# Feed-forwards as one sequence of 16 tiles, and the drain of the second int8 attention, in a four-block transformer kernel

**Profiler page.** The page is one execution under the profiler, slowest core; times in us unless marked ns, Lnnn a source line. Parts: engine busy times, 40 slices in busy tenths (PEclk is TensorE's granted clock), DMA queues, the critical chain, the costliest instruction groups (busy, mean ns, idle before and its releaser), DMA issues.

```text
span 1010.7 us, 23625 instructions
## 1 busy us (share of the span) xinstructions
PE 863.8 (85%) x8576; PEld 527.4 (52%) x8576; DVE 734.2 (73%) x1592; ACT 627.8 (62%) x1551; POOL 554.4 (55%) x1069
## 2 busy tenths in 40 slices
PE   5988888875555887998998799999888889999996
PEld 2344444443433554554765455655555557676765
DVE  4688888878775654566657576767647787999986
ACT  0789999958885313554355446565546467686875
POOL 2578888866563422764444555566434354647433
PEclk9689999975555989999999999999999999999998
DMA  9500000000000000000000001000000000000000
GB/s 268 163 2 1 1 0 1 2 1 1 1 1 0 1 1 1 1 3 2 1 1 3 14 25 25 22 24 23 3 2 3 1 2 1 2 6 7 7 7 22
DMA packets 23580, 16.48 MB, mean 16 GB/s; under 512 B 8745, under 2 KB 20401, under 8 KB 23345
## 3 DMA queue, kind: packets, MB, share of 16 engines
q1 hardware_dynamic: 23472, 15.06, 5.2%
HBM read 10.85 MB, written 1.05 MB: 12 GB/s over the span
## 4 chain that ended last, share of the span: by engine, by line
PE 51%; DVE 20%; POOL 10%; ACT 8%; issue 7%; SPq 1%; DMA 1%; POOLq 0%; DVEq 0%; ACTq 0%
POOL sb_E L2316 8%; PE ps_context L798 5%; ACT sb_E L1266 5%; PE ps_context L801 3%; PE ps_scores L874 3%; DVE sb_inv_den L1806 2%; PE ps_scores L898 2%; PE ps_turned L712 2%; PE ps_scores L751 2%; PE ps_scores L791 2%; PE ps_turned L1166 2%; PE ps_turned L1168 2%; PE ps_turned L1167 2%; PE ps_turned L1104 2%; DVE sb_neg_half L1774 2%
## 5 line engine op out<-in xcount | busy, mean ns | idle before, releaser
L1266 ACT ACTIVATE sb_E<-ps_scores,sb_neg_max,sb_score_scale 128x256 f32<-128x256 f32 (+1 forms) x384 | 191.0, 513 | 20.7 <-DVE sb_neg_max L1567 14.7
L2316 POOL TENSOR_SCALAR sb_E<-sb_E,sb_inv_sum 128x256 f16<-128x256 f32 x256 | 124.3, 486 | 29.9 <-DVE sb_inv_sum L1603 10.7
L1519 ACT ACTIVATE sb_E<-ps_scores,sb_ff_bias 128x512 f32<-128x512 f32 x128 | 88.2, 691 | 45.1 <-PE ps_scores L1145 41.6
L1774 DVE TENSOR_REDUCE sb_neg_half<-ps_scores 128x16 f32<-128x1024 f32 x48 | 58.6, 1222 | 67.1 <-PE ps_scores L874 67.1
L1586 DVE TENSOR_REDUCE sb_neg_quad<-ps_scores 128x2 f32<-128x512 f32 (+1 forms) x96 | 64.3, 684 | 42.4 <-PE ps_scores L753 30.3
L712 PE MATMUL ps_turned<-sb_ident 128*128 128x512 f16 x262 | 78.1, 419 | 9.7 <-DVE sb_ident_b L2183 9.7
L1294 ACT ACTIVATE sb_E<-ps_scores 128x512 f32<-128x512 f32 x96 | 57.0, 598 | 46.4 <-PE ps_scores L793 45.2
L1391 ACT ACTIVATE sb_E<-ps_scores 128x1024 f32<-128x1024 f32 x48 | 49.2, 1024 | 54.3 <-PE ps_scores L906 54.3
L1562 DVE TENSOR_REDUCE sb_neg_raw<-ps_scores 128x4 f32<-128x1024 f32 x64 | 77.6, 1212 | 5.5 <-PE ps_scores L684 5.4
L1266 ACT ACTIVATION_READ_ACCUMULATOR sb_E<-ps_scores,sb_neg_max,sb_score_scale 128x1 f32 x384 | 78.6, 205 | 0.0
L2251 POOL TENSOR_SCALAR sb_veps<-sb_mv 128x2 f32<-128x2 f32 x72 | 20.1, 279 | 104.0 <-DVE sb_mv L1544 100.6
(11 more groups left out here) (302 smaller groups left out, 2568.3 us busy)
## 6 DMA issues: line engine op xcount, KB each, us to landing
sb_moe_up<-in_moe_up SPq DMA_DIRECT2D x1, 2048.0 KB
sb_KS<-sb_qk_parts SPq DMA_DIRECT2D x96, 16.0 KB, 1.8
sb_QS<-sb_qk_parts SPq DMA_DIRECT2D x96, 16.0 KB, 1.8
sb_rows<-in_rows SPq DMA_DIRECT2D x1, 1216.0 KB, 7.2
out_x<-sb_raw_context SPq DMA_DIRECT2D x8, 128.0 KB, 1.9
sb_X<-in_x SPq DMA_DIRECT2D x1, 768.0 KB, 9.2
sb_square<-in_square SPq DMA_DIRECT2D x1, 768.0 KB, 10.7
sb_ctxT<-in_ctxT SPq DMA_DIRECT2D x1, 512.0 KB, 11.1
```

The source lines that it names most:

```text
L1266: last = act.activation(E[:, ring, head], SC[t % 2][:, head], ACT.Exp, bias=neg_max[:, ring, h:h + 1], scale=scale, accum_out=row_sum[:, r ...
L1519: last = act.activation(U_full[:, n % RING, :], banks[n % 4], ACT.Gelu, bias=bias, scale=1 / WEIGHT_SCALE)
L1774: dve.tensor_reduce(neg_half[:, n % 2, :, :, :].rearrange("p x i g -> p (x i g)"), SC[0][:, :].rearrange("p (h k) -> p h k", k=CTX), AX.X, ...
L2316: last = pool.tensor_scalar(E16[:, ring, SEQ * h:SEQ * h + SEQ], E[:, ring, SEQ * h:SEQ * h + SEQ], inv_sum[:, ring, h:h + 1], HALF, ALU.m ...
```

**Old kernel.**

- time, median of 3 runs: 1007.96 us (1006.08 to 1011.53)
- profiled execution: 1012.56 us, span 1010.7 us
- busy, share of the span: PE 85%, DVE 73%, ACT 62%, POOL 55%
- mean granted TensorE clock: 0.919
- chain of waits, by engine: PE 51%, DVE 20%, POOL 10%, ACT 8%, issue 7%

**Computes.**

```python
def L0(x, context):                                # quantised block
    h1 = _ln(x); x = _attn(h1, h1, ...) + x        # a1: int8 self-attention
    h2 = _ln(x); x = _attn(h2, context, ...) + x   # a2: int8 attention on the context
    h3 = _ln(x)
    hg = h3 @ ff_w1 + ff_b1                        # f0: 128 -> 2 x 512
    a, g = jnp.split(hg, 2, axis=-1)
    return a * gelu(g) @ ff_w2 + ff_b2 + x
def L1(x, context, xa_mask):
    x = x + attention(_ln(x), _ln(context), xa_mask)                       # x1
    return x + gelu(_ln(x) @ fc1_w + fc1_b) @ fc2_w + fc2_b                # f1: 128 -> 512
def L2(x, context):
    return _ln(attention(x, context) + x)                                  # x2
def L3(x, context):                                # sa (causal), ca, moe (8 experts)
    ...
```

**Modification.**

- Both feed-forwards run as a sequence of 16 tiles: the down matmuls stay two tiles behind the up matmuls, across the chunks too. U becomes a ring of three buffers and hT a ring of two (in free parts of KBD). Chunks after the second are turned after tile 2 of the chunk before. Statistics, inverse deviations and norms of a chunk are placed about a chunk earlier, and the take of a chunk's sum into X stands in tile 1 of the next.
- The set-up of x1 and x2 is spread over other tiles, and the stacked biases are scaled and copied by GpSimd in place of VectorE. The steps of x1 and x2 that are interleaved with f0 and f1 stand at other tiles.
- In a2 the output product (G) runs one step later, beside V and not beside T, TAIL is one a2 step longer, and passes 1 to 3 get four matmuls per step by the function that a1 already has (keep_clock): 512 columns wide, into a bank that the next transposes overwrite. VectorE's maxima stand ahead of the next norm's statistics in a1 and a2.

```diff
             self.ahead = dict(self.ahead, V=0)
-            self.rounds = [[(("Q0", 0), ("K0", 256)), (("V", 0),)], [(("G", 0), ("T", 256))]]
...
-        self.delay = {"O": self.lag + 1, "G": self.lag + (2 if self.over_self else 1)}
+            self.rounds = [[(("Q0", 0), ("K0", 256)), (("V", 0), ("G", 256))], [(("T", 0),)]]
...
+        self.delay = {"O": self.lag + 1, "G": self.lag + 2}
...
+def turned_at(c):
...
+    return 2 if c else "end"
...
         c, k = step
-        return [("C", c)] if k == "turn" else [("C", c + 1)] if k == "end" and c < NCHUNK - 1 else []
+        return [("C", c)] if k == "turn" else [("C", c + 1)] if k == turned_at(c) and c < NCHUNK - 1 else []
...
 F0 = LAYERS[2]
-TAIL = [(A2, 4, 0), (A2, 4, 1), (F0, 0, None), (A2, 4, 2), (F0, 0, 0), (A2, 4, 3), (F0, 0, 1), (A2, 5, 0), (F0, 0, 2),
-        (A2, 5, 1), (F0, 0, 3)]
-TURN_BEFORE = (4, 3)
+TAIL = [(A2, 4, 0), (A2, 4, 1), (A2, 4, 2), (F0, 0, None), (A2, 4, 3), (F0, 0, 0), (A2, 5, 0), (F0, 0, 1), (A2, 5, 1),
+        (F0, 0, 2), (A2, 5, 2), (F0, 0, 3)]
+TURN_BEFORE = (5, 0)
...
 PLAN = [(F0, (0, "end"))] + chunk_of(F0, 1)
-PLAN += chunk_of(F0, 2, *zip((0, 1, 2, 3), [(X1, ("norm",)), (X1, ("normed",))] + context_of(X1)[:2]))
-PLAN += chunk_of(F0, 3, *zip((0, 1, 2, 2, 3, 3), context_of(X1)[2:] + run_of(X1, -4, -1)))
+PLAN += chunk_of(F0, 2, *zip((0, 2, 3), [(X1, ("norm",)), (X1, ("normed",))] + context_of(X1)[:1]))
+PLAN += chunk_of(F0, 3, *zip((0, 1, 2, 2, 2, 3, 3), context_of(X1)[1:3] + run_of(X1, -4, -4) + context_of(X1)[3:] + run_of(X1, -3, -1)))
...
 PLAN.insert(PLAN.index((F1, (0, 0))), (X1, 18))
-PLAN += chunk_of(F1, 1, *zip(range(4), context_of(X2))) + chunk_of(F1, 2)
+PLAN += chunk_of(F1, 1, *zip((0, 3), context_of(X2))) + chunk_of(F1, 2, *zip((0, 3), context_of(X2)[2:]))
...
         setup_v = ctx.enter_context(nc.semaphore("s_setup_v"))
-        V_FLOAT = 14
+        V_FLOAT = 12
         P_FLOAT = 4
+        PLAIN_BIAS = 6
...
         U_full = E[:, :, :].rearrange("p r (s k) -> p (r s) k", s=2)
+        U_ring = (U[:, 0, :], U[:, 1, :], KBD[:, 0, 2 * UNIT:3 * UNIT].bitcast(F32))
+        h_ring = (hT[:, :, :].rearrange("p a k -> p (a k)"), KBD[:, 0, UNIT:2 * UNIT].bitcast(F32))
...
                 up(L, B, c, k)
-                if k > 0:
-                    down(L, B, c, k - 1)
+                if k > 1:
+                    down(L, B, c, k - 2)
...
                     keep_clock(t, 2 if n_rounds > 0 else 4)
+                elif 1 <= p <= 3:
+                    keep_clock(t, 4)
...
                 n = L.tiles * c + k
-                dst, h = SC[k % 2], hT[:, :, :].rearrange("p a k -> p (a k)")
+                dst, h = SC[k % 2], h_ring[c % 2]
...
                     chunk_turn(L, B, c)
-                elif k == "end":
-                    if c < NCHUNK - 1:
-                        chunk_turn(L, B, c + 1)
+                elif isinstance(k, int):
+                    up(L, B, c, k)
+                if k == turned_at(c) and c < NCHUNK - 1:
+                    chunk_turn(L, B, c + 1)
+                if isinstance(k, int) and L.tiles * c + k > 1:
+                    down(L, B, *divmod(L.tiles * c + k - 2, L.tiles))
+                if k == "end" and c == NCHUNK - 1:
+                    down(L, B, c, L.tiles - 2)
                     down(L, B, c, L.tiles - 1)
-                else:
-                    up(L, B, c, k)
-                    if k > 0:
-                        down(L, B, c, k - 1)
...
             def chunk_step(L, B, c, k):
-                if L is F0:
-                    if isinstance(k, int):
-                        gate(L, B, c, k)
-                    if c == 1 and k in (0, 1, 2):
-                        setup_float(k)
-                    if (c, k) == (2, 0):
-                        setup_float(3)
-                if k == 0 and c < NCHUNK - 1:
-                    if L is F1:
-                        dve.wait_ge(S["x_added"], B["x_added"] - NBATCH + 2 * c + 4)
-                    next_stats(B, c)
-                if k == 2 and c < NCHUNK - 1:
-                    next_norms(B, c)
-                if L is F0 and c == NCHUNK - 1:
+                more = c < NCHUNK - 1
+                if L is F0 and isinstance(k, int):
+                    gate(L, B, c, k)
+                if L is F0 and (c, k) in ((1, 0), (1, 3), (2, 0)):
+                    setup_float({(1, 0): 0, (1, 3): 1, (2, 0): 3}[c, k])
+                if c == 0 and k == 0:
+                    stats_of(L, B, 1)
+                if c == 0 and k == 2:
+                    norms_of(L, B, 1)
+                if c == 0 and k == 3:
+                    stats_of(L, B, 2)
+                if c > 0 and k == 1:
+                    take(L, B, c - 1)
+                    if more:
+                        norms_of(L, B, c + 1)
+                if k == "turn":
+                    chunk_hT(L, B, c)
+                if more and k == turned_at(c):
+                    chunk_hT(L, B, c + 1)
+                if c == 1 and k == 2:
+                    stats_of(L, B, 3)
+                if L is F0 and (c, k) in ((2, 3), (3, 1)):
...
                     for b in range(2):
-                        if k == 0:
+                        if c == 2:
...
                             norm_stats(NB, b, b)
-                        if k == 2:
+                        else:
...
                             norm_apply(NB, b, b)
-                if k == "turn":
-                    chunk_hT(L, B, c)
-                if k == "end":
-                    if c < NCHUNK - 1:
-                        chunk_hT(L, B, c + 1)
+                if k == "end" and not more:
...
                 if k == 0:
-                    next_stats(B, c)
+                    stats_of(L, B, 1)
                 if k == 2:
-                    next_norms(B, c)
+                    norms_of(L, B, 1)
+                if k == 3:
+                    stats_of(L, B, 2)
...
                     dve.wait_ge(loaded["x_rest"], N_LOADS["x_rest"])
+                quant_maxima(L, B, p, t)
...
                     norm_stats(NB, batch, b)
-                quant_maxima(L, B, p, t)
...
                 dve.wait_ge(S["chunk_turned"], B["chunk_turned"] + c + 1)
-                dve.tensor_scalar(hT[:, :, :].rearrange("p a k -> p (a k)"), bank_of(L, "C", c)[:, :], col(L.name + "_g"),
-                                  col(L.name + "_b"), ALU.mult, ALU.add).then_inc(S["chunk_hT"], 1)
+                dve.tensor_scalar(h_ring[c % 2], bank_of(L, "C", c)[:, :], col(L.name + "_g"), col(L.name + "_b"), ALU.mult,
+                                  ALU.add).then_inc(S["chunk_hT"], 1)
...
                 dve.wait_ge(S["act"], B["act"] + n + 1)
-                dve.scalar_tensor_tensor(U[:, k % 2, :], SC[k % 2][:, 0:512], ff_bias[:, k:k + 1], act_g[:, k % 2, :],
+                dve.scalar_tensor_tensor(U_ring[n % 3], SC[k % 2][:, 0:512], ff_bias[:, k:k + 1], act_g[:, k % 2, :],
...
-            def next_stats(B, c):
+            def stats_of(L, B, c):
+                if L is F1:
+                    dve.wait_ge(S["x_added"], B["x_added"] - NBATCH + 2 * c + 2)
                 for b in range(2):
-                    norm_stats(B, 2 * c + 2 + b, b)
...
-            def next_norms(B, c):
+                    norm_stats(B, 2 * c + b, b)
...
+            def norms_of(L, B, c):
                 for b in range(2):
-                    wait(dve, S["x_based"], B["x_based"] + 2 * c + 1 + b)
-                    norm_apply(B, 2 * c + 2 + b, b)
+                    wait(dve, S["x_based"], B["x_based"] + 2 * c - 1 + b)
+                    norm_apply(B, 2 * c + b, b)
...
                                          half_rows[:, :, None].to_broadcast([P, QUADS, CTX])))
-                if part == 2:
-                    link(dve.tensor_scalar(stack_bias[:, :, 0, :], stack_bias[:, :, 0, :], SCALE, None, ALU.mult))
-                    for u in range(QUADS):
-                        group = slice(32 * u, 32 * u + 32)
-                        last = dve.tensor_copy(plain_bias[group, :, :], stack_bias[group, :, :, u])
-                    link(last)
...
                 pool.memset(VCTX[:, :, :, :], 0.0).then_inc(values_cleared, 1)
...
+                pool.tensor_scalar(stack_bias[:, :, 0, :], stack_bias[:, :, 0, :], SCALE, 0.0, ALU.mult, ALU.add)\
+                    .then_inc(float_p, 1)
+                pool.wait_ge(float_p, P_FLOAT + 1)
+                for u in range(QUADS):
+                    group = slice(32 * u, 32 * u + 32)
+                    last = pool.tensor_copy(plain_bias[group, :, :], stack_bias[group, :, :, u])
+                last.then_inc(float_p, 1)
+                pool.wait_ge(float_p, PLAIN_BIAS)
...
-            def chunk_norms(L, B, c):
+            def inverses_of(B, c):
...
                     inverse_std(B, 2 * c + b, b)
...
+            def bases_of(L, B, c):
...
             def chunk_step(L, B, c, k):
-                if L is F0 and (c, k) == (0, "end"):
-                    chunk_norms(L, B, 1)
```

(35 more changed lines are left out.)

**After the run.** New time over old: 0.9894, so faster.

The changed kernel takes 999.67 us (median of 13 runs, 996.1 to 1011.36), the one before 1011.53 us beside it (13 runs, 1005.89 to 1017.97). The ratio is 0.9894, 95% interval 0.9864 to 0.9923: about 11 us faster, where 20 were forecast. The profiled execution took 999.67 us, with a span of 997.8 us.

What follows compares the result with a forecast made beforehand. TensorE was taken to pace the gated feed-forward without staying fed, and ScalarE's 21.61 busy of 25 us to limit the second int8 attention's gain. 1008 - 13 - 6 - 1 = 988 us, 8 in 10 between 974 and 1001 us.

Steps and rivals of the forecast that it cites:

- two thirds of 20.7 us: Gated feed-forward, 325 to 400 us: two thirds of TensorE's 20.7 us idle or paid twice would go, -13 us.
- half of the limit: Second int8 attention: half of the at most 12 us (13% of about 90 us) would be gained, -6 us.
- strongest slow case: Second int8 attention: filler doesn't raise the clock, costs 22 us; feed-forward gains only 10, so 1020 us; slower overall 0.06.
- little is left: Plain feed-forward: TensorE already busy 23.93 of 25 us, so only -1 us.

Runs made afterwards that it cites:

- the int8 part alone: Kernel before plus only later output product, longer tail, filler matmuls in a2 and maxima ahead of statistics, no feed-forward changes: 1010.35 us beside 1011.87, ratio 0.9985.

**Why the prediction was half right.**

The main cause of the measured gain is the gated feed-forward (f0), forecast at -13 us. Its stage, from its first up matmul to the first scores of the cross-attention behind it (x1), went from 74.7 to 61.8 us. With the int8 part alone put into the kernel before it took 71.9 us, so 10.1 us came with the new sequence, and four further kernels that keep this sequence took 61.3 to 61.9 us there. The mechanism held: with downs two tiles back and norms and set-up elsewhere, TensorE idled 8.6 us in the stage and not 14.9. Fed more steadily, it was granted clock 0.95 and not 0.89, and the low clock cost it 2.7 us and not 6.6.

The size was in part luck. The forecast took two thirds of 20.7 us of idle and low-clock time; by the stage's own window that time fell from 21.5 to 11.2 us, which is half. The other 2.6 us are work of a2's end that is no longer done inside the stage. Of the parts of the new sequence the norms, turns and spread set-up gave the larger: with one tile of lag and the rest kept, f0 took 66.0 us, 5.9 below the 71.9, and the second tile gave the last 4.2. Even those are not the lag's alone, for the extra waits (6.9 us in three) were for VectorE's take of the last chunk's sum, which stood where two tiles of lag hide it. Of the 8.6 us of idle that are left, the largest wait but one, 2.5 us, is for norms that ran while GpSimd did set-up work: four normalisations took 3.00 us there, 1.51 us in the other chunks.

The step that failed is the second int8 attention (a2), where a later output product, filler matmuls and an earlier place of the maxima were to give half of what ScalarE's idle share allowed: "I count half of the limit, -6 us". The stage gave 0.5 us (105.8 to 105.3 us; the forecast had called it about 90), and 3.3 us with what the longer tail took out of f0. With the int8 part alone the kernel took 1010.35 us beside 1011.87, no difference that can be measured (gain of 5 us to loss of 2). The wait for the context ahead of the output product did vanish (21.9 us of TensorE idle to nothing), and it had been on the loop that set the length: the profile's chain of waits goes through the context and the output product once every 12.92 us. The clock did rise (0.50 to 0.84). The steady pair of units still took 12.93 us, 12.92 before.

What the forecast left out is what the maxima meet at their new place. Behind the output product the maxima of one unit start 1.1 us later after TensorE's value round, while GpSimd's multiply of 1.90 us stays where it was, and VectorE's scaling of eight numbers per row ends only when that multiply does: 1.62 us for 0.23, with ScalarE idle 2.3 us ahead of its exponentials. Moving this one small instruction to ScalarE made the stage 98.9 us and not 105.3 and the kernel 990.9 us (ratio to the one before 0.9797, against 0.9894). In the kernel before, the steady pairs had no such hold-up, and a2 took 105.8 us. So the forecast gain was there, 6.9 us without the hold-up, and the hold-up took it back. How the 6.9 us divide between the later product, the filler, the order of the maxima and the moved instruction itself is not shown, nor why the old loop and the new one came out equally long.

With the hold-up in place the filler gave nothing: with it left out, at clock 0.50, the pairs took 12.94 us and the kernel 998.1 us. The strongest slow case, filler that costs 22 us, did not come: it asked for a clock that does not rise, and the filler went into time that TensorE had idled.

The trace bears out the Trainium skill, page SBUF — State Buffer, section Who interferes with whom: a VectorE tensor_scalar in a mode with two ports and a GpSimd instruction exclude each other, and the second to issue blocks until the first ends. Which mode the scaling ran in no trace shows. By that page the maxima's reduction never contends, and in this trace it takes 1.21 us beside GpSimd too.

The plain feed-forward (f1), forecast at -1 us, cost 2.2 us: 35.0 to 37.2 us, and with its old order put back alone, 35.0 us again (kernel 996.91 us, ratio 0.986, whose interval overlaps that of the changed kernel). TensorE was busy 33.92 of 35 us there before; such a stage has next to nothing to win by more lag, and its norms now stand behind a take that comes a tile later, so that TensorE waits 0.9 and 1.4 us for them. The reading "little is left" was right, the sign it led to was not: a move that can't gain can still cost.

What adds up, in single profiles: f0 -12.9, a2 -0.5, f1 +2.2, the cross-attentions behind them (x1, x2) -0.6 and +2.6, self- and cross-attention of the last block +2.2 us: -7.0 us, and -6.1 us in the first int8 attention (a1), together the 13 us by which the spans differ. The measured ratio is worth 8 to 14 us. The a1 part is not the order of its maxima: with the old order back a1 took 211.5 us too, and 217.5 us before. The half clock at its start lasted 24 us in the profile of before and 10 in that of after. It is hardly in the measured gain either: with the int8 part alone a1 was as short, and the kernel's median was 1.5 us below that of the kernel before, with an interval that ends at a gain of 5 us. The stages behind f1 run code that did not change and moved between profiles of different kernels (x2 67.2 to 71.1 us, the next two stages 232.6 to 236.0 us), so their few microseconds are not assigned.

**What to carry to other kernels.**

In a loop of several engines, taking out a wait on the loop that sets the period gains only as far as the next loop allows, and the move itself can make that next loop longer. Follow the cycle once round in its new order before counting a gain, and afterwards compare the period, not the busy share. When an instruction moves by a microsecond, look at what GpSimd is doing at its new place; a VectorE instruction on tiny SBUF operands can be held until a GpSimd one ends (1.62 us for 0.23 here), and the profile counts the wait as VectorE's busy time (a mean of 0.83 us for eight numbers per row was the sign). And apply a schedule only to the stage that has the idle time: the same two-tile sequence that gave 10 to 13 us where TensorE was 80% busy cost 2.2 us where it was 97% busy.

**What the runs showed of the hardware that was not expected.**

- A VectorE tensor_scalar of 128x8 floats took 0.23 us alone and 1.5 to 2.0 us (mostly 1.62) beside a GpSimd tensor_tensor of 128x1024 floats, ending within 0.04 us of it. The kernel before has this twice too, outside its steady pairs. ScalarE did the same scaling in 0.31 us, and in 0.29 us while that multiply ran.
- The clock of a2 could be moved between 0.50 and 0.77 to 0.84 in windows of 25 us by 48 matmuls of 512 columns, and the stage's time did not follow (104.1 us without, 105.3 us with them), with the hold-up in place both times.
